# Moving the gates' bias sums from VectorE to GpSimd, and reordering the start of the modulated block

## The chip, the cores and the metric

One Trainium2 chip, 8 cores. Every core runs the same program on two of the sixteen batches; no core talks to another. The time of a run is the device time in microseconds (us) of the slowest core. A profiled execution also has a span, from the first to the last instruction of one core, which is a little shorter than its time.

PE is TensorE (PEld its weight loads), DVE is VectorE, ACT is ScalarE, POOL is GpSimd, SP the engine that issues most of the DMAs.

## What is computed

Two residual blocks on x of 16 batches x 128 x 256, in float32, cut to what matters here:

```python
x = x + L0(x, cond, Wq, Wo)           # attention with 8 heads over the 256 columns, masked by cond
ada = cond @ ada_w + ada_b            # 6 x 256 numbers per batch
shift1, scale1, gate1, shift2, scale2, gate2 = split(ada, 6)
x1 = ln(x) * (1 + scale1) + shift1
q, k, v = split(x1 @ qkv_w + qkv_b)   # 16 heads of 128
y = softmax(q k^T / sqrt(128)) v
x_ = x + gate1 * (y @ out_w + out_b)
x2 = ln(x_) * (1 + scale2) + shift2
x_ = x_ + gate2 * (gelu(x2 @ ffn_w1 + b1) @ ffn_w2 + b2)
x = x + x_
```

## The kernel before

**Stages.** A core holds its two batches (b = 0, 1) with 128 rows or columns on the partitions. The first block (L0) runs up to about 24 us. Its last steps overlap the start of the second block (24 to 42 us): the ada rows, the first layer norm, the modulation, and the projections of units 0 and 1. Then a loop over steps j = 0 to 7 works through the 16 heads in units of two. A unit's weights come as one DMA of four pieces of 512 columns (q, k, v and a share of out_w). The feed-forward part follows from about 97 us.

**Split products.** From unit 2 on, a weight piece is split in a high half (a cast by ACT for even pieces, by DVE for odd ones: `high`) and a low half (a subtraction by POOL: `low`). PE multiplies three terms (`products`, L291). PE's `project` and `values` wait for POOL's counter `pool_lo`.

**Order.** Each engine has one queue, written out by hand, and waits on semaphores; nothing is reordered. What matters around the change:

- PE, after the last two `shift` calls: `turn(2)` (transposes of L0's third group, L479), `ada_rows` (16 matmul instructions, L500), `weigh(3)`, `turn_ada` (three transposes, L510), `turn_rows(0, 0)` (batch 0's normalised rows, L528), `turn(3)`, `turn_context(1)` (L486). Then `first_queries` (L597), `project_context(1)` (L492), the rest of the first queries and keys of batch 0 (L605), `first_values(0, (0,))` (three products, L619), `turn_rows(0, 1)`, the other three value products, `attend(0)` (scores, L651), and, after ACT's modulation of batch 1, its queries, keys and values. Then the loop: `values`, `weigh_values`, `project` of queries and of keys, `turn_probs` (L658), `result`, `attend`.
- DVE, at the start of the second block: layer norm of batch 0, `contexts(2)`, `modulations` (three small operations, L992 to L997, then `contexts(3)`), the copy of the context of batch 1 (L1045, released by `turn_context(1)`, releases `project_context(1)`), `split_rows(0)`, `add_context(1)` and the layer norm of batch 1. Then `keys` (L1064), `values` (L1084), `largest` (L1088), `split_rows(1)`, `add_gate(0)`, `normal_probs(0)` (L1093, L1096), `add_gate(1)`, `keys` of batch 1. In the loop each step has `largest`, two `high` casts (L942), `normal_probs` (the normalising multiply, L1096), `values`, `outputs` (L1101), `keys` and `turned` (L1106).
- ACT: the copy of the ada rows out of PSUM (L860), `modulate` (L816: two activations for a batch; the first of batch 0 releases `first_queries`), the exponents of the probabilities, the even `high` casts.
- POOL: low halves unit by unit (L349). After those of unit 3 stands `residual(0)`, after those of unit 4 `residual(1)`: gate x out_b (L357), plus X (L361), into `res1`. It waits for DVE's counter `dve_p` of normalised steps. At the end POOL makes `gate2 * b2` (L408).
- SP: after the first four units' weights it waits for the ada rows, writes those of the gates to DRAM (`gate_rows`), reads them back to all partitions (`gate`, four DMAs, L334), and goes on with the weights of units 4 to 9, each behind POOL's low halves of the unit four earlier.

`add_gate(g)` adds the gates' part of ada_b (in `row`) to `gate` in place, for both batches at once: 128 x 512.

Of the kernel before, what the change touches and what calls it, by code (L numbers as in the profile page):

```python
# [22 lines left out]
ALU = mybir.AluOpType  # L23
# [76 lines left out]
ADA_COLS = 6 * DIM // ADA_BLOCKS  # L100
ADA_TURNS = ADA_COLS // P

# [10 lines left out]
def build(nc, x, cond, first, small, rows, ada_w, weights, out):  # L113
# [8 lines left out]
    with top:  # L122
# [37 lines left out]
        gate = sb("gate", [P, NB, 2 * DIM])  # L160
        qb_s = sb("qb_s", [P, H])
        xn = sb("xn", [P, NB, DIM])
        ln = [Norm(sem, sb, b) for b in range(NB)]
# [37 lines left out]
        def out_bank(j):  # L201
# [23 lines left out]
        pool_cond, pe_rest, act_ol, dve_mod = sem("pool_cond"), sem("pe_rest"), sem("act_ol"), sem("dve_mod")  # L225
        act_half, l_back = sem("act_half"), sem("l_back")
        gate_rows = nc.dram_tensor("gate_rows", (3 * NB, DIM), F32, kind="Internal").ap()
        pe_ada, act_ada, pe_adaT, dve_ada, dve_qb, l_gate, dve_gate, pool_r1, pool_r2, pool_yg = (sem(n) for n in (
            "pe_ada", "act_ada", "pe_adaT", "dve_ada", "dve_qb", "l_gate", "dve_gate", "pool_r1", "pool_r2", "pool_yg"))
        dve_xn, pe_xn, act_m, dve_mf, dve_m = (sem(n) for n in ("dve_xn", "pe_xn", "act_m", "dve_mf", "dve_m"))  # L230
# [71 lines left out]
        with nc.Block() as block:  # L302

            @block.sync
            def _(sp):
                def unit(i):
                    if i >= RAW_SLOTS:

                        before = i - RAW_SLOTS
                        sp.wait_ge(pool_lo, max(low_done(p) for p in range(PIECES * before, PIECES * (before + 1))  # L310
                                                if p in LOW_ORDER))
                        if before < WHOLE:
                            sp.wait_ge(pool_v, 2 * (before + 1))
# [12 lines left out]
                unit(2)  # L326
                sp.dma_start(row[:, :], rows.partition_broadcast(P)).then_inc(l_rows, 16)
                unit(3)
                sp.wait_ge(act_ada, 1)
                sp.dma_start(gate_rows[:, :], ada_s[HP::HP // NB, P:P + DIM]).then_inc(l_back, 16)  # L330
                sp.wait_ge(l_back, 16)
                for b in range(NB):
                    for g in range(2):
                        sp.dma_start(gate[:, b, g * DIM:(g + 1) * DIM],  # L334
                                     gate_rows[4 * g + b, :].partition_broadcast(P)).then_inc(l_gate, 16)
                for i in range(4, ALL_UNITS):
                    unit(i)
                for b in range(NB):
                    sp.wait_ge(dve_out, b + 1)
                    sp.dma_start(out[b], yt[:, b, :]).then_inc(stored, 16)  # L340
                sp.wait_ge(stored, 16 * NB)

            @block.gpsimd
            def _(pool):
                def low(p):
# [4 lines left out]
                                       ALU.subtract).then_inc(pool_lo, 1)  # L350

                def residual(b):

                    pool.wait_ge(dve_gate, 1)
                    pool.wait_ge(pe_oT, GROUPS)
                    pool.wait_ge(dve_p, b + 2)
                    pool.tensor_tensor(res1[:, b, :], gate[:, b, 0:DIM], row[:, OUT_B:OUT_B + DIM],  # L357
# [8 lines left out]
                for n in range(2, GROUPS):  # L366
# [6 lines left out]
                pool.tensor_copy(cond_w[:, :, :].rearrange("p k (b r) -> p k b r", b=NB),  # L373
                                 condT[:, :, :, None].to_broadcast([P, KT, NB, HP // NB])).then_inc(pool_cond, 1)
                for u in range(WHOLE):

# [10 lines left out]
                for i in range(EARLY, SPLIT_UNITS):  # L387
                    for p in range(i * PIECES, (i + 1) * PIECES):
                        if p == SPLIT_UNITS * PIECES - 1:
                            pool.wait_ge(dve_p, STEPS)  # L390
                        low(p)
                    if i - EARLY in range(NB):
                        residual(i - EARLY)

# [10 lines left out]
                second_residual(1)  # L405
                pool.wait_ge(dve_gate, 2)
                for b in range(NB):
# [8 lines left out]
            def _(pe):  # L416
# [77 lines left out]
                def ada_rows():  # L494

                    pe.wait_ge(pool_cond, 1)
                    pe.wait_ge(l_ada, 16)
                    for k in range(KT):
                        for c in range(ADA_BLOCKS):
                            last = nc.tensor.matmul(Ab[c * HP:(c + 1) * HP, 0:ADA_COLS],  # L500
                                                    cond_w[:, k, :],
                                                    adaw[:, k, c * ADA_COLS:(c + 1) * ADA_COLS], start=(k == 0),
                                                    stop=(k == KT - 1))
# [75 lines left out]
                shift(HEADS0 - 1)  # L579
                turn(GROUPS - 2)  # L580
                ada_rows()
                weigh(GROUPS - 1)
                turn_ada()
                turn_rows(0, 0)
                turn(GROUPS - 1)
                turn_context(1)

# [104 lines left out]
                for u in range(WHOLE):  # L692
                    raw_landed(pe, u)
                first_queries()
                project_context(1)
                project_whole(Qb, 0, 0, (1,)).then_inc(pe_q, 1)
                pe.wait_ge(dve_ada, 2)
                project_whole(Kb, 1, 0).then_inc(pe_k, 1)
                first_values(0, (0,))
                turn_rows(0, 1)  # L700
                first_values(0, (1,)).then_inc(pe_v, 1)
                attend(0)
# [97 lines left out]
            def _(act):  # L800
# [10 lines left out]
                def modulate(use, b, shift, scale):  # L811

                    act.wait_ge(dve_ada, 3)
                    act.wait_ge(pe_xn, NB * use + b + 1)
# [118 lines left out]
            def _(dve):  # L933
# [41 lines left out]

                def add_gate(g):
                    dve.wait_ge(l_gate, 16 * 2 * NB)
                    at = (G1, G2)[g]
                    w = gate[:, :, g * DIM:(g + 1) * DIM]
                    dve.tensor_tensor(w, w, row[:, None, at:at + DIM].to_broadcast([P, NB, DIM]), ALU.add).then_inc(dve_gate, 1)  # L980

                def add_context(b):
# [3 lines left out]
                def modulations():  # L986

                    dve.wait_ge(pe_adaT, 1)
                    turned = Abt[:, 0:ADA_COLS].rearrange("p (q h e b r) -> p h e q b r", q=ADA_TURNS, h=2, e=2, b=NB)
                    by_half = ada[:, :, :].rearrange("p (h m) b -> p h m b", h=2)  # L990
                    bias = sml[:, S_ADAB:S_ADAB + 8].rearrange("p (h m) -> p h m", h=2)
# [156 lines left out]
                def add_attention(b):  # L1148
                    dve.wait_ge(dve_gate, 1)
                    dve.wait_ge(pe_yb, b + 1)  # L1150
# [12 lines left out]
                def finish(b):  # L1163
                    dve.wait_ge(pe_f2, b + 1)
                    dve.wait_ge(pool_r2, NB + b + 1)
                    dve.tensor_tensor(yt[:, b, :], Fb[b][:, 0:DIM], gate[:, b, DIM:2 * DIM], ALU.mult).then_inc(dve_yt, 1)
# [123 lines left out]
```

## Time and profile before

| | |
|---|---|
| runs | 117.48 us median of 3 (115.65 to 128.51) |
| the profiled execution | 115.72 us; span of its slowest core 113.9 us |
| spans of the 8 cores | 113.1 to 113.9 us |
| granted TensorE clock | 0.994 on core 0, 1.000 on the others |
| PE busy | 106.9 us (94% of the span) |
| DVE, ACT, POOL busy | 83.5, 57.5, 55.1 us |
| DMA | 15.07 MB, mean 132 GB/s |

The busy shares say which engine has much to do. Which one sets the end is told by the chain that ended last: it is followed back from the last instruction, at each step to what released it or to the instruction before it on its engine. The timeline gives each instruction's start and length and, in brackets, how long its engine was idle before it and what ended that. Matmuls are pipelined: the next one starts before the end of the last, so PE's pace is read from start to start.

### The profile page before, as it was taken

What the parts mean: (1) busy time and instruction counts of PE and PEld (TensorE: products, weight loads), DVE (VectorE), ACT (ScalarE), POOL (GpSimd) and SP (SyncE); (2) the same over time, 40 slices, a digit from 0 to 9 for tenths busy, and PEclk for the clock granted to TensorE, in tenths of its full rate; (3) what the DMA queues carried; (4) which work ended last, traced back from release to release, by engine and by line L of the source; (5) the groups of instructions that cost most, each with busy time, mean ns of one, the idle gap of its engine ahead of it and who ended that gap; (6) DMA issues with size and microseconds to landing.
All of it is one profiled execution on the core that took longest, in us unless ns stands there. A gap on an engine that the chain in (4) does not pass through costs nothing.

```text
span 113.9 us, 2362 instructions; the slowest of 8 cores (113.1 to 113.9 us)
## 1 busy us (share of the span) xinstructions
PE 106.9 (94%) x887; PEld 95.0 (83%) x887; DVE 83.5 (73%) x177; ACT 57.5 (51%) x166; POOL 55.1 (48%) x57
## 2 busy tenths in 40 slices
PE   7999999997999979999999999999999998899980
PEld 3767566565989979999999999999999987899970
DVE  3467856976869995697986977849866977872771
ACT  4305754766644941661653635617626843573700
POOL 3000466000048689979689479098291221189100
PEclk9999999999999999999999999999999999999997
DMA  3799999994050089999192190000000000000002
GB/s 98 172 328 302 340 302 332 408 306 178 17 158 12 0 262 285 282 293 288 69 285 89 23 305 40 6 0 0 0 0 0 6 0 0 6 6 3 0 17 75
DMA packets 3322, 15.07 MB, mean 132 GB/s; under 512 B 359, under 2 KB 1645, under 8 KB 1902
## 3 DMA queue, kind: packets, MB, share of 16 engines
q1 hardware_dynamic: 3166, 14.78, 41.4%
q10 hardware_dynamic: 144, 0.14, 0.4%
q8 instruction: 7, 0.11, 0.4%
q14 instruction: 5, 0.04, 0.1%
HBM read 14.65 MB, written 0.27 MB: 131 GB/s over the span
## 4 chain that ended last, share of the span: by engine, by line
PE 81%; DVE 12%; issue 2%; ACT 2%; DVEq 0%; ACTq 0%
PE bank L291 33%; PE bank L768 6%; PE bank L668 6%; PE bank L651 5%; PE bank L437 4%; PE bank L464 3%; PE bank L658 3%; DVE mx L960 3%; PE bank L449 3%; PE bank L423 2%; PE bank L605 2%; PE bank L541 2%; DVE V L1096 2%; PE bank L519 1%; PE bank L500 1%
## 5 line engine op out<-in xcount | busy, mean ns | idle before, releaser
L349 POOL TENSOR_TENSOR w_lo<-raw,w_hi 128x512 fp32r<-128x512 f32 x21 | 26.8, 1301 | 21.0 <-DVE xn L1231 13.0
L880 ACT ACTIVATE V<-bank,nm 128x128 f32<-128x128 f32 x32 | 11.3, 366 | 20.5 <-DVE nm L1088 20.5
L349 POOL TENSOR_TENSOR last_lo<-raw,last_hi 128x512 fp32r<-128x512 f32 x9 | 13.0, 1452 | 6.2 <-DVE V L1096 4.8
L291 PE MATMUL bank<-mod_hi,w_hi 128*128 128x256 f32 x48 | 14.0, 292 | 0.6 <-DVE K L1064 0.6
L291 PE MATMUL bank<-mod_hi,w_lo 128*128 128x256 f32 x48 | 13.5, 281 | 0.0
L291 PE MATMUL bank<-mod_lo,w_hi 128*128 128x256 f32 x48 | 13.5, 281 | 0.0
L960 DVE TENSOR_REDUCE mx<-bank 128x2 fp32r<-128x512 f32 x16 | 10.0, 683 | 3.9 <-PE bank L437 3.9
L836 ACT ACTIVATE pt<-bank 128x512 f32<-128x512 f32 x16 | 8.5, 597 | 8.3 <-PE bank L449 8.2
L291 PE MATMUL bank<-last_hi,q_hi 128*128 128x256 f32 x56 | 10.9, 293 | 0.0
L873 ACT ACTIVATE Q<-bank,qb_s 128x256 f32<-128x256 f32 (+1 forms) x20 | 7.4, 435 | 6.1 <-PE bank L291 5.2
L1088 DVE TENSOR_REDUCE nm<-bank 128x4 f32<-128x512 f32 x8 | 5.5, 692 | 6.4 <-PE bank L651 6.3
L291 PEld LDWEIGHTS bank<-mod_hi,w_hi 128*128 128x128 f32 x48 | 9.0, 188 | 0.9 <-DVE K L1064 0.9
L291 PEld LDWEIGHTS bank<-mod_hi,w_lo 128*128 128x128 f32 x48 | 9.1, 189 | 0.0
L291 PEld LDWEIGHTS bank<-mod_lo,w_hi 128*128 128x128 f32 x48 | 9.0, 188 | 0.0
L291 PEld LDWEIGHTS bank<-last_hi,q_hi 128*128 128x128 f32 x56 | 8.5, 189 | 0.3 <-DVE q_hi L1101 0.2
L668 PE MATMUL bank<-mask,V 128*128 128x128 f32 x64 | 8.6, 278 | 0.2
L809 ACT CAST w_hi<-raw 128x512 fp32r<-128x512 f32 x15 | 8.5, 623 | 0.0
L651 PE MATMUL bank<-K,Q 128*128 128x128 f32 x64 | 8.4, 274 | 0.0
L668 PEld LDWEIGHTS bank<-mask,V 128*128 128x128 f32 x64 | 7.8, 191 | 0.6 <-DVE mask L1106 0.6
L768 PE MATMUL bank<-xm,raw 128*128 128x128 f32 x64 | 7.5, 276 | 0.7 <-ACT xm L816 0.7
L768 PEld LDWEIGHTS bank<-xm,raw 128*128 128x128 f32 x64 | 7.3, 192 | 0.9 <-issue 0.9
L651 PEld LDWEIGHTS bank<-K,Q 128*128 128x128 f32 x64 | 7.9, 191 | 0.1
(148 smaller groups left out, 275.4 us busy)
## 6 DMA issues: line engine op xcount, KB each, us to landing
raw<-in_weights SPq DMA_DIRECT2D x10, 1024.0 KB, 9.4
adaw<-in_ada_w SPq DMA_DIRECT2D x1, 1536.0 KB, 8.7
row<-in_rows SPq DMA_DIRECT2D x1, 1536.0 KB, 20.5
gate<-gate_rows SPq DMA_DIRECT2D x4, 128.0 KB, 3.2
X<-in_x SPq DMA_DIRECT2D x2, 128.0 KB, 2.9
out<-ctxT SPq DMA_DIRECT2D x2, 128.0 KB, 1.9
fst<-in_first ACTq DMA_DIRECT2D x1, 132.0 KB, 2.1
sml<-in_small SPq DMA_DIRECT2D x1, 90.0 KB, 9.5
```

The costliest lines, as they stand in the source:

```text
L291: last = nc.tensor.matmul(bank, l(k), r(k), start=(start and i == 0), stop=(stop and i == len(terms) - 1))
L349: pool.tensor_tensor(low_of(unit, c0, PIECE), raw_piece(p), high_of(unit, c0, PIECE).bitcast(F32), ALU.subtract).then_inc(pool_lo, 1)
L437: last = nc.tensor.matmul(ring[(4 * n + h) % RING0][:, kt * DIM:(kt + 1) * DIM], k_rows[r, n, kt * P:(kt + 1) * P], q_rows[r, n, 0:DIM], s ...
L651: last = nc.tensor.matmul(score_bank(j)[:, i * T:(i + 1) * T], Q[:, u % KEPT, i % UH, b, :], K[:, u % KEPT, i % UH, b, :], start=True, sto ...
L668: last = nc.tensor.matmul(out_bank(j)[:, i * T:(i + 1) * T], V[:, u % KEPT, b, i % UH * DH:(i % UH + 1) * DH], pT[:, i, :], start=(i == 0 ...
L768: last = nc.tensor.matmul(Hb[n % len(Hb)][:, c % 2 * T:(c % 2 + 1) * T], raw_of(W1_UNIT, k * MLP + c * P, P), mod[:, k, one[b]], start=(k ...
L809: nc.scalar.copy(high_of(unit, c0, PIECE), raw_piece(p)).then_inc(act_hi, 1)
L836: nc.scalar.activation(pt[:, n % 2, h // 2, h % 2, :], ring[i % RING0][:, :], ACT.Exp, scale=DK ** -0.5).then_inc(act_exp, 1)
L873: last = nc.scalar.activation(dst, Qb[:, i * n:(i + 1) * n], ACT.Identity, bias=qb_s[:, h:h + 1], scale=SC)
L880: last = nc.scalar.activation(probs[:, j % 2, i, :], score_bank(j)[:, i * T:(i + 1) * T], ACT.Exp, bias=nm[:, j % 2, i:i + 1], accum_out=s ...
L960: dve.tensor_reduce(mx[:, i % RING0, :], ring[i % RING0][:, :].rearrange("p (k q) -> p k q", k=2), AX_X, ALU.max, negate=True).then_inc(dv ...
L1088: dve.tensor_reduce(nm[:, j % 2, :], score_bank(j)[:, :].rearrange("p (i k) -> p i k", k=T), AX_X, ALU.max, negate=True).then_inc(dve_mx, 1)
```

## The change

In words:

- The two `add_gate` operations leave DVE. POOL has `bias_gate`: `residual(b)` begins with the sum for the first gate of its batch (128 x 256), and one operation for the second gate of both batches (128 x 512) stands after the low halves of unit 7. The residuals move from behind units 3 and 4 to behind units 5 and 6, and wait for two more normalised steps (`dve_p` b + 4).
- The columns of the ada rows are dealt to the four row blocks so that each has a shift, a scale and a gate tile of 128. `turn_ada` then transposes two tiles and not three; the gate tile is the third. The gates' DMAs follow that layout (the same number of them).
- `modulations` has two operations that do not depend on each other: shift plus bias, and RSTD_SCALE x scale plus a bias (`scale_b`) that POOL makes beforehand, right after the copies of cond.
- PE: `ada_rows` comes directly behind the shifts; `turn(2)` moves behind `turn_rows(0, 0)`; `turn_context(1)` moves behind `first_queries`; `turn_rows(0, 1)` moves behind all six value products of batch 0. On DVE `contexts(2)` moves behind the modulations.

```diff
-ADA_TURNS = ADA_COLS // P
+ADA_TILES = ADA_COLS // P
+ADA_TURNS = ADA_TILES - 1
@@ SP
-                sp.dma_start(gate_rows[:, :], ada_s[HP::HP // NB, P:P + DIM]).then_inc(l_back, 16)
+                sp.dma_start(gate_rows.rearrange("g e b c -> (g e b) c"), ada_s[0::HP // NB, 2 * P:3 * P]).then_inc(l_back, 16)
@@ POOL
+                def bias_gate(batches, g):
+                    w = gate[:, batches, g * DIM:(g + 1) * DIM]
+                    at = (G1, G2)[g]
+                    n = batches.stop - batches.start
+                    pool.tensor_tensor(w, w, row[:, None, at:at + DIM].to_broadcast([P, n, DIM]), ALU.add).then_inc(pool_gate, 1)
                 def residual(b):
-                    pool.wait_ge(dve_gate, 1)
+                    pool.wait_ge(l_gate, 16 * 2 * NB)
                     pool.wait_ge(pe_oT, GROUPS)
-                    pool.wait_ge(dve_p, b + 2)
+                    pool.wait_ge(dve_p, b + 4)
+                    bias_gate(slice(b, b + 1), 0)
+                    pool.wait_ge(pool_gate, b + 1)
@@ POOL, after the copies of cond
+                pool.tensor_scalar(scale_b[:, :, :], sml[:, S_ADAB:S_ADAB + 8].rearrange("p (g q e) -> p g q e", g=2, q=2)[:, :, 1],
+                                   1.0, RSTD_SCALE, ALU.add, ALU.mult).then_inc(pool_scale, 1)
@@ POOL, after the low halves of unit i
-                    if i - EARLY in range(NB):
-                        residual(i - EARLY)
+                    if i in (5, 6):
+                        residual(i - 5)
+                    if i == UNITS - 1:
+                        bias_gate(slice(0, NB), 1)
@@ PE, ada_rows
+                    tiles = adaw[:, :, :].rearrange("p k (g q e c) -> p k g e q c", g=2, q=ADA_TILES, e=2)
-                                                    adaw[:, k, c * ADA_COLS:(c + 1) * ADA_COLS], start=(k == 0),
+                                                    cond_w[:, k, :], tiles[:, k, c // 2, c % 2], start=(k == 0),
@@ PE
                 shift(HEADS0 - 1)
-                turn(GROUPS - 2)
                 ada_rows()
                 weigh(GROUPS - 1)
                 turn_ada()
                 turn_rows(0, 0)
+                turn(GROUPS - 2)
                 turn(GROUPS - 1)
-                turn_context(1)
...
                 first_queries()
+                turn_context(1)
                 project_context(1)
...
                 first_values(0, (0,))
+                first_values(0, (1,)).then_inc(pe_v, 1)
                 turn_rows(0, 1)
-                first_values(0, (1,)).then_inc(pe_v, 1)
                 attend(0)
@@ ACT, modulate
-                    act.wait_ge(dve_ada, 3)
+                    act.wait_ge(dve_ada, 2)
@@ DVE, modulations
-                    dve.tensor_tensor(by_half[:, :, 0:3, :], turned[:, :, 0, :, :, 0],
-                                      bias[:, :, 0:3, None].to_broadcast([P, 2, 3, NB]), ALU.add).then_inc(dve_ada, 1)
-                    dve.tensor_tensor(by_half[:, :, 3, :], turned[:, :, 1, 0, :, 0],
-                                      bias[:, :, 3, None].to_broadcast([P, 2, NB]), ALU.add).then_inc(dve_ada, 1)
-                    dve.wait_ge(dve_ada, 2)
-                    dve.tensor_scalar(by_half[:, :, 2:4, :], by_half[:, :, 2:4, :], 1.0, RSTD_SCALE, ALU.add,
-                                      ALU.mult).then_inc(dve_ada, 1)
+                    dve.tensor_tensor(by_use[:, :, 0], turned[:, :, 0, :, :, 0],
+                                      bias[:, :, 0, :, None].to_broadcast([P, 2, 2, NB]), ALU.add).then_inc(dve_ada, 1)
+                    dve.wait_ge(pool_scale, 1)
+                    dve.scalar_tensor_tensor(by_use[:, :, 1], turned[:, :, 1, :, :, 0], RSTD_SCALE,
+                                             scale_b[:, :, :, None].to_broadcast([P, 2, 2, NB]), ALU.mult,
+                                             ALU.add).then_inc(dve_ada, 1)
+                    contexts(2)
                     contexts(3)
@@ DVE
-                contexts(2)
                 dve.wait_ge(l_small, 16)
                 modulations()
...
                 split_rows(1)
-                add_gate(0)
                 normal_probs(0)
-                add_gate(1)
                 keys((0, 1), 1)
@@ DVE, add_attention and finish: they wait for pool_gate in place of dve_gate
```

## Rows read from the trace of the kernel before

**Rows 1.** The page, part 4: the chain that ended last, by engine.

```profile
PE 81%; DVE 12%; issue 2%; ACT 2%; DVEq 0%; ACTq 0%
```

**Rows 2.** The chain in order of time: start us, length us, engine, tile, line, count.

```profile
23.75 0.33 PE bank L479 x2
...
33.29 0.69 PE bank L619 x3
...
58.39 1.62 PE bank L291 x12
...
74.54 1.41 PE bank L291 x12
```

**Rows 3.** Timeline, 39 to 44 us: start, length, engine, line, operation, out<-in, [idle before <-releaser].

```profile
39.28 3.11 POOL L349 TENSOR_TENSOR last_lo<-raw,last_hi 128x512 fp32r<-128x512 f32 x2 [0.28 <-ACT last_hi L809]
...
39.48 1.78 DVE L980 TENSOR_TENSOR gate<-gate,row 128x512 f32<-128x512 f32 x1
...
39.68 0.28 PE L291 MATMUL bank<-mod_hi,w_hi 128*128 128x256 f32 x1
...
41.18 0.68 DVE L1064 TENSOR_TENSOR K<-bank,sml 128x512 f32<-128x512 f32 x1
...
41.91 0.39 PE L291 MATMUL bank<-mod_hi,w_hi 128*128 128x256 f32 x1 [0.65 <-DVE K L1064]
...
43.44 0.60 PE L658 MATMUL bank<-fst,V 128*128 128x128 f32 x4
```

**Rows 4.** Timeline, 26 to 30 us: ada transposes to the context's projection.

```profile
26.29 0.55 PE L510 MATMUL bank<-fst,ada_s 128*128 128x128 f32 x3
...
27.22 0.17 DVE L997 TENSOR_SCALAR ada<-ada 128x8 f32<-128x8 f32 x1
...
27.43 0.81 ACT L816 ACTIVATE xm<-bank,ada 128x128 f32<-128x128 f32 x2 [0.62 <-DVE ada L997]
...
28.20 1.06 PE L597 MATMUL bank<-xm,raw 128*128 128x128 f32 x8
28.40 0.42 DVE L1045 COPY ctxT<-bank 128x256 f32<-128x256 f32 x1 [0.45 <-PE bank L486]
...
29.09 0.60 PE L492 MATMUL bank<-ctxT,sml 128*128 128x256 f32 x2
```

**Rows 5.** Timeline, 33 to 36 us: batch 1's modulation and the queries behind it.

```profile
33.39 0.81 ACT L816 ACTIVATE xm<-bank,ada 128x128 f32<-128x128 f32 x2 [1.57 <-PE bank L528]
...
34.71 1.50 PE L605 MATMUL bank<-xm,raw 128*128 128x128 f32 x12
```

**Rows 6.** Timeline of GpSimd, 49 to 92 us.

```profile
49.02 0.74 POOL L357 TENSOR_TENSOR oT<-gate,row 128x256 f32<-128x256 f32 x1 [0.84 <-DVE V L1096]
...
66.09 3.77 POOL L349 TENSOR_TENSOR w_lo<-raw,w_hi 128x512 fp32r<-128x512 f32 x3 [2.04 <-ACT w_hi L809]
...
74.14 3.77 POOL L349 TENSOR_TENSOR w_lo<-raw,w_hi 128x512 fp32r<-128x512 f32 x3 [2.86 <-ACT w_hi L809]
77.86 1.46 POOL L349 TENSOR_TENSOR last_lo<-raw,last_hi 128x512 fp32r<-128x512 f32 x1
...
90.54 1.30 POOL L349 TENSOR_TENSOR last_lo<-raw,last_hi 128x512 fp32r<-128x512 f32 x1 [4.75 <-DVE V L1096]
```

**Rows 7.** Timeline of VectorE, 64 to 83 us.

```profile
64.45 0.69 DVE L1096 TENSOR_TENSOR V<-V,rinv 128x512 f32<-128x512 f32 x1
...
71.69 0.69 DVE L1096 TENSOR_TENSOR V<-V,rinv 128x512 f32<-128x512 f32 x1
...
78.11 1.50 DVE L942 CAST last_hi<-raw 128x512 fp32r<-128x512 f32 x1
...
79.73 0.69 DVE L1096 TENSOR_TENSOR V<-V,rinv 128x512 f32<-128x512 f32 x1
...
82.02 0.69 DVE L1064 TENSOR_TENSOR K<-bank,sml 128x512 f32<-128x512 f32 x1 [0.40 <-PE bank L291]
```

**Rows 8.** Timeline of TensorE, 82 to 84 us: the scores of step 6.

```profile
82.96 1.05 PE L651 MATMUL bank<-K,Q 128*128 128x128 f32 x8
```

More of the change, by code:

```diff
@@ L161, in build @@
         qb_s = sb("qb_s", [P, H])
+        scale_b = sb("scale_b", [P, 2, 2])
         xn = sb("xn", [P, NB, DIM])
@@ L225, in build @@
         pool_cond, pe_rest, act_ol, dve_mod = sem("pool_cond"), sem("pe_rest"), sem("act_ol"), sem("dve_mod")
[L226 to L229, printed above, removed]
+        act_half, l_back, pool_scale = sem("act_half"), sem("l_back"), sem("pool_scale")
+        gate_rows = nc.dram_tensor("gate_rows", (2, 2, NB, P), F32, kind="Internal").ap()
+        pe_ada, act_ada, pe_adaT, dve_ada, dve_qb, l_gate, pool_gate, pool_r1, pool_r2, pool_yg = (sem(n) for n in (
+            "pe_ada", "act_ada", "pe_adaT", "dve_ada", "dve_qb", "l_gate", "pool_gate", "pool_r1", "pool_r2", "pool_yg"))
         dve_xn, pe_xn, act_m, dve_mf, dve_m = (sem(n) for n in ("dve_xn", "pe_xn", "act_m", "dve_mf", "dve_m"))
@@ L333, in _ @@
                     for g in range(2):
-                        sp.dma_start(gate[:, b, g * DIM:(g + 1) * DIM],
-                                     gate_rows[4 * g + b, :].partition_broadcast(P)).then_inc(l_gate, 16)
+                        sp.dma_start(gate[:, b, g * DIM:(g + 1) * DIM].rearrange("p (e c) -> p e c", e=2),
+                                     gate_rows[g, :, b, :].partition_broadcast(P)).then_inc(l_gate, 16)
                 for i in range(4, ALL_UNITS):
@@ L405, in _ @@
                 second_residual(1)
-                pool.wait_ge(dve_gate, 2)
+                pool.wait_ge(pool_gate, NB + 1)
                 for b in range(NB):
@@ L497, in ada_rows @@
                     pe.wait_ge(l_ada, 16)
+                    tiles = adaw[:, :, :].rearrange("p k (g q e c) -> p k g e q c", g=2, q=ADA_TILES, e=2)
                     for k in range(KT):
                         for c in range(ADA_BLOCKS):
-                            last = nc.tensor.matmul(Ab[c * HP:(c + 1) * HP, 0:ADA_COLS],
-                                                    cond_w[:, k, :],
-                                                    adaw[:, k, c * ADA_COLS:(c + 1) * ADA_COLS], start=(k == 0),
+                            last = nc.tensor.matmul(Ab[c * HP:(c + 1) * HP, 0:ADA_COLS].rearrange("r (q c) -> r q c", c=P),
+                                                    cond_w[:, k, :], tiles[:, k, c // 2, c % 2], start=(k == 0),
                                                     stop=(k == KT - 1))
@@ L974, in contexts @@
                                       ALU.mult).then_inc(dve_ctx, 1)
[L976 to L980, printed above, removed]
                 def add_context(b):
@@ L988, in modulations @@
                     dve.wait_ge(pe_adaT, 1)
-                    turned = Abt[:, 0:ADA_COLS].rearrange("p (q h e b r) -> p h e q b r", q=ADA_TURNS, h=2, e=2, b=NB)
-                    by_half = ada[:, :, :].rearrange("p (h m) b -> p h m b", h=2)
-                    bias = sml[:, S_ADAB:S_ADAB + 8].rearrange("p (h m) -> p h m", h=2)
-                    dve.tensor_tensor(by_half[:, :, 0:3, :], turned[:, :, 0, :, :, 0],
-                                      bias[:, :, 0:3, None].to_broadcast([P, 2, 3, NB]), ALU.add).then_inc(dve_ada, 1)
-                    dve.tensor_tensor(by_half[:, :, 3, :], turned[:, :, 1, 0, :, 0],
-                                      bias[:, :, 3, None].to_broadcast([P, 2, NB]), ALU.add).then_inc(dve_ada, 1)
-                    dve.wait_ge(dve_ada, 2)
-                    dve.tensor_scalar(by_half[:, :, 2:4, :], by_half[:, :, 2:4, :], 1.0, RSTD_SCALE, ALU.add,
-                                      ALU.mult).then_inc(dve_ada, 1)
+                    turned = Abt[:, 0:ADA_TURNS * P].rearrange("p (q g e b r) -> p g q e b r", q=ADA_TURNS, g=2, e=2, b=NB)
+                    by_use = ada[:, :, :].rearrange("p (g q e) b -> p g q e b", g=2, q=2)
+                    bias = sml[:, S_ADAB:S_ADAB + 8].rearrange("p (g q e) -> p g q e", g=2, q=2)
+                    dve.tensor_tensor(by_use[:, :, 0], turned[:, :, 0, :, :, 0],
[5 more added lines that the diff above has]
+                    contexts(2)
                     contexts(3)
@@ L1148, in add_attention @@
                 def add_attention(b):
-                    dve.wait_ge(dve_gate, 1)
+                    dve.wait_ge(pool_gate, b + 1)
                     dve.wait_ge(pe_yb, b + 1)
@@ L1164, in finish @@
                     dve.wait_ge(pe_f2, b + 1)
+                    dve.wait_ge(pool_gate, NB + 1)
                     dve.wait_ge(pool_r2, NB + b + 1)
```

## The prediction

> **What bounds the kernel now.** I read the page first: the chain that ended last lies on PE for 81% of the span and on DVE for 12% [rows 1]. So a cheaper operation on another engine pays only where PE waits for it. The chain in order of time then shows where that is. From 41.9 to 83 us PE runs one product behind the other, apart from two `result` places of twelve products, of which one is listed: it takes 1.62 us where the next of the kind takes 1.41 [rows 2]. PE waits 0.2 there for DVE's `outputs`. The change touches the stretch in front (24 to 42 us) and, through GpSimd's queue, the loop.
>
> In front of 42 us the timeline has one plain stall. PE has the query products of unit 2 from 39.68 and could start its key products 1.41 us later, but starts them at 41.91, released by DVE's K [rows 3]. K stood behind `add_gate(1)`, which took 1.78 us: GpSimd ran two operations from 39.28 to 42.39, and DVE's add had to sit out the first. The turn of probabilities behind these products starts at 43.44; without a wait 39.68 + 2 x 1.41 = 42.50 would do. That wait is worth 0.94 us.
>
> I work in the old trace's times; a shift of all engines alike changes no wait.
>
> **Part 1, the adds off DVE.** Both adds leave DVE's queue, so K can start where `add_gate(1)` stood, at 39.48 at the latest, and ends by 40.2; PE wants it at 41.1. Gain: 0.94.
>
> **Part 2, the front.** `turn(2)` ahead of the ada rows was 0.33 of the chain [rows 2]. Three ada transposes took 0.55 us [rows 4]; eight 128-column products start 0.89 apart from first to next (28.20 to 29.09), 0.11 each, so the third transpose is 0.11. The third modulation operation is 0.17 long [rows 4]; the two left are of like size (the new one has three operands: 0.15 to 0.22), so I count 0.15. ScalarE's modulation of batch 0 moves from 27.43 to 27.43 - 0.59 = 26.84. Its first half (0.40) releases the first queries, at about 27.4 in place of 28.20.
>
> This 0.8 is not kept. Before, the context of batch 1 was turned ahead of the first queries, and DVE's copy (28.40, 0.42 long) lay under them. Now it goes behind: queries end at 27.4 + 0.89 = 28.3, two transposes need 0.4, the copy 0.42, so the projection starts at 29.17, against 29.09 before [rows 4], and PE has nothing between. A first product behind an idle stretch also takes 0.39 in place of 0.28 [rows 3]. I take 0.18 later. Bounds: 0 (the copy's end as before) and 0.4 (if `contexts(2)`, now behind the modulations, makes the turn late; by 0.5 each for the two contexts it ends at 27.85, so it has 0.4 to spare). The strided read of the ada weights changes no count of instructions; I count nothing, and up to 0.2 in the bounds.
>
> **Part 3, row transposes later.** `turn_rows(0, 1)` goes behind three products, 0.69 in the chain [rows 2]. ScalarE's modulation of batch 1 started at 33.39 and took 0.81 [rows 5]; it now starts at 33.39 + 0.18 + 0.69 = 34.26 and ends at 35.07. PE's queries of batch 1 want it and started at 34.71 [rows 5], right behind the scores; now about 35.2 with a tenth from ScalarE to PE. Total lateness 0.5, of which 0.32 is this part's. Bounds: 0.1 and 0.5. What is late behind it is only PE's own queue, as far as the products at 39.68.
>
> Parts 1 to 3: -0.94 + 0.18 + 0.32 = -0.44.
>
> **Part 4, GpSimd in the loop.** One 128x256 operation takes 0.74 [rows 6]; with the added sum a residual is three of them, 2.4 with its own waits between, and the sum for the second gate is one 128x512 (1.26, a third of 3.77). The scale rows made early fall into GpSimd's long wait for weights and cost nothing; the l_gate wait is long satisfied, as the gates land long before. SP's next weights wait for the last low half of older units and are three units ahead, so nothing queues behind GpSimd there.
>
> What matters is who meets whom. DVE's cast at 78.11 took 1.50: GpSimd's operation ended at 77.86 + 1.46 = 79.32 and the cast 0.29 later [rows 6, 7]. The gate's add, like the normalising multiply a two-input operation of 512 columns, ended at 41.26, some 0.5 behind the first of GpSimd's two there (39.28 + 1.46) [rows 3]. So a multiply that meets one should end about 0.55 behind it. The residuals no longer stand ahead of the low halves of units 4 and 5, which come up to 0.8 earlier. So do the casts, the multiply and `outputs` behind them, and the two waits go: 0.21 at the listed one [rows 2], I count 0.18 for the other, -0.39 in all.
>
> The price comes two steps later. The multiply of step 3 (64.45, now up to 0.8 earlier) ends at 64.4; residual 0 runs to 66.9; the low halves of unit 6 start then, not at 66.09 [rows 6], and end at 72.3. The multiply of step 4 (71.69 before) meets the last one and ends at 72.9, not 72.38; `outputs` behind it makes PE's result wait 0.2 (bounds 0 and 0.3). Residual 1 then runs to 75.5, the low halves of unit 7 start there, not at 74.14, and end at 80.9. The multiply of step 5 found GpSimd free at 79.73; now it sits out the last operation and ends at 81.45, not 80.42. Two operations of 0.6 follow, so K of unit 7 starts at 82.6, not 82.02 [rows 7], and ends at 83.3. PE's scores of step 6 started at 82.96 [rows 8], and PE is 0.2 early by then: it waits 0.5 (bounds: 0, if DVE catches an earlier gap; 1.1, if one more operation of 1.26 comes between). Behind them the chain goes through DVE and ScalarE, so this is paid in full. The second gate's sum (1.26) comes after that multiply; its cover is GpSimd's idle 4.75 before 90.54 [rows 6], of which it takes under 1; were the cover gone, it would push the next multiply, on the chain, by as much as it is late.
>
> **The lock.** In the rows the waiting DVE instruction goes in at the first gap between two GpSimd operations: 79.32, then 0.29 [rows 6, 7]. The Trainium skill, "SBUF — State Buffer", section "Summary: rules for kernel authors", says that a DVE operation with two SBUF inputs and a GpSimd operation that reads SBUF exclude each other fully, and that the later to issue waits for the earlier to finish. It speaks against giving GpSimd more to do beside DVE. Read literally, GpSimd's next operation, queued earlier, might pass the waiting DVE; the sum would then be the third rival's 116.9, by the rows it is 115.6.
>
> **The sum.** The profiled execution took 115.72 (span 113.9). 115.72 - 0.44 - 0.39 + 0.2 + 0.5 = 115.59, so **115.6**. The times shown have a median of 117.48, 1.8 above that execution, and the lowest is 115.65; a median after may stand as high above its own profile.
>
> **Rivals.**
> - *No late meeting.* GpSimd's queue falls so that the multiply of step 5 gets its gap and K is in time. For it: 0.4 us of GpSimd's phase decides which gap DVE gets. Against it: the low halves of unit 7 must end at 80 or earlier. 115.6 - 0.2 - 0.5 = 114.9.
> - *The wait was not the adds.* K at 41.18 would be released by something else, so PE waits on as before. For it: K's own row names no releaser. Against: the add's row ends exactly there [rows 3]. 115.6 + 0.94 = 116.5.
> - *Slower: GpSimd passes DVE once more.* Place: the multiply of step 5 against the low halves of unit 7. Price: one operation more, 1.26, on the chain: 116.9. It decides as soon as the multiply ends after 82.2. For it: four operations stand back to back; against: in the rows DVE always took the next gap.
> - *The front is kept.* If the projection of the context did not wait, parts 2 and 3 would cost nothing: 115.6 - 0.5 = 115.1. Against: copy and projection depend on each other, with no PE work between.
>
> **How the numbers follow.** Forecast 0.47 (own range 115.0 to 116.3: the part bounds 0.3 up or down about the sum, taken together), no late meeting 0.20, one operation more 0.14, wait not the adds 0.06, front kept 0.06; 0.07 for what I have not seen. All named cases lie within 2% of 115.72 (113.4 to 118.0), about what a measurement of this kernel can tell from no change. So within 2%: 0.93 from the cases, less a little for the spread of a median, 0.91; the rest 0.04 faster and 0.05 slower. The lower end is 114.6 (no late meeting and the smaller bounds of part 3); the upper end takes in 116.9 and a median that stands 1.8 above the sum: 117.5.
>
> **What would show it.** Right: no add on DVE and K's row about 39 to 40; PE's key products of unit 2 behind the query products with no idle; first queries near 27.4, then an idle PE of about 0.5 before the context's projection; the row transposes behind six value products and an idle 0.3 before batch 1's queries; results of steps 1 and 2 at 1.41; the multiply of step 5 at about 1.7 instead of 0.69 and a scores row of step 6 that waits for K. Wrong: a multiply of step 5 of 0.69 (no late meeting), an idle PE before the key products of unit 2 (the wait was not the adds), or one before unit 6's or 7's products on GpSimd's low halves.

## The result, and the profile after

The changed kernel takes 116.74 us (median of 6; 116.42 to 118.48) where the one before, run beside it, takes 115.61: a ratio of 1.0079, 95% interval 1.0048 to 1.011. The forecast of 115.6 was a gain of 0.1; it became a loss of 0.9 by the ratio (the medians lie 1.1 apart, the lowest times 0.9). In some executions of most kernels single cores take 1.5 to 2 us longer, in a few those of one die 10; so ratios and spans leave out executions over 1.5% above the fastest of their kernel, and the table of the experiments gives the lowest time too.

The page of the changed kernel (busy time; the chain by engine):

```profile
PE 107.7 (94%) x886; PEld 95.4 (83%) x886; DVE 82.8 (72%) x174; ACT 57.5 (50%) x166; POOL 58.0 (50%) x61
PE 74%; DVE 16%; ACT 3%; DMA 2%; issue 2%; SPq 0%; DVEq 0%; ACTq 0%
```

DVE is busy 0.7 less and POOL 2.9 more. Yet DVE's share of the chain grew from 12% to 16% [rows 1]. Taking work off an engine did not take the engine off the path.

The timeline of PE, core 3, in the front:

```profile
27.69 1.13 PE L611 MATMUL bank<-xm,raw 128*128 128x128 f32 x8 [0.32 <-ACT xm L831]
29.55 0.70 PE L507 MATMUL bank<-ctxT,sml 128*128 128x256 f32 x2 [0.52 <-DVE ctxT L1053]
35.50 3.84 PE L619 MATMUL bank<-xm,raw 128*128 128x128 f32 x32
40.56 0.28 PE L293 MATMUL bank<-mod_hi,w_hi 128*128 128x256 f32 x1
43.43 0.60 PE L672 MATMUL bank<-fst,V 128*128 128x128 f32 x4
```

This core comes out of L0's last shifts 0.23 late: its ada rows start at 23.98 in the chain, where `turn(2)` started at 23.75 in the trace before [rows 2]. The 0.23 is taken off in the differences that follow. The first queries come 0.74 earlier than before and the context's projection 0.23 later [rows 4], batch 1's queries 0.56 later [rows 5], the query products of unit 2 0.65 later. These run on into the key products without a gap, and the turn of probabilities at 43.43 is 0.24 early [rows 3].

Then the timeline of DVE, same core, at steps 1 and 5:

```profile
48.15 1.26 DVE L1104 TENSOR_TENSOR V<-V,rinv 128x512 f32<-128x512 f32 x1
50.53 1.18 DVE L957 CAST last_hi<-raw 128x512 fp32r<-128x512 f32 x1
51.63 0.68 DVE L1072 TENSOR_TENSOR K<-bank,sml 128x512 f32<-128x512 f32 x1
...
80.56 1.58 DVE L1104 TENSOR_TENSOR V<-V,rinv 128x512 f32<-128x512 f32 x1
```

and that of POOL, which DVE meets there:

```profile
43.67 3.76 POOL L351 TENSOR_TENSOR w_lo<-raw,w_hi 128x512 fp32r<-128x512 f32 x3 [1.30 <-ACT w_hi L824]
47.38 1.48 POOL L351 TENSOR_TENSOR last_lo<-raw,last_hi 128x512 fp32r<-128x512 f32 x1
50.14 3.94 POOL L351 TENSOR_TENSOR w_lo<-raw,w_hi 128x512 fp32r<-128x512 f32 x3 [1.28 <-ACT w_hi L824]
...
80.11 1.47 POOL L351 TENSOR_TENSOR last_lo<-raw,last_hi 128x512 fp32r<-128x512 f32 x1
81.55 1.74 POOL L359 TENSOR_TENSOR gate<-gate,row 128x512 f32<-128x512 f32 x1
```

The same place in the trace before, POOL and then DVE (core 0):

```profile
42.80 3.94 POOL L349 TENSOR_TENSOR w_lo<-raw,w_hi 128x512 fp32r<-128x512 f32 x3 [0.41 <-ACT w_hi L809]
46.70 1.47 POOL L349 TENSOR_TENSOR last_lo<-raw,last_hi 128x512 fp32r<-128x512 f32 x1
...
48.15 0.69 DVE L1096 TENSOR_TENSOR V<-V,rinv 128x512 f32<-128x512 f32 x1
...
49.96 0.96 DVE L942 CAST last_hi<-raw 128x512 fp32r<-128x512 f32 x1
50.84 0.68 DVE L1064 TENSOR_TENSOR K<-bank,sml 128x512 f32<-128x512 f32 x1
```

The first three lines of each are the news, told in the traces' own times. In the trace before, POOL's low halves of unit 3 ran from 42.80 to 48.17, and the multiply of step 1 went in at 48.15, just as they ended, and took 0.69. Now they start 0.87 later (0.64 without this core's 0.23), behind ACT's cast, and the last ends at 48.86; the multiply, ready at the same 48.15, sits it out (+0.57). The low halves of unit 4 start at 50.14, no longer behind `residual(0)`, and the cast at 50.53 meets their first one (+0.22 on 0.96). So K of unit 3 starts 0.79 later than the 50.84 of before. The last lines of the change's two views are step 5, where the forecast placed the meeting.

What PE makes of it, in the chain of core 3 in order of time (start, length, what):

```profile
52.46 1.13 PE bank L665 x8
53.59 1.44 PE bank L293 x12
...
55.92 2.87 PE bank L293 x24
...
59.23 1.41 PE bank L293 x12
...
67.17 1.41 PE bank L293 x12
...
75.11 1.47 PE bank L293 x12
...
84.08 1.13 PE bank L665 x8
```

And in the chain of the kernel before (scores of step 2, a group of 24, scores of step 6):

```profile
51.92 0.89 PE bank L651 x8
...
55.11 2.84 PE bank L291 x24
...
83.13 0.91 PE bank L651 x8
```

PE's wait for K in the change (total, times, longest):

```profile
PE bank L665 <- DVE K L1072: 0.8, 2, 0.5
```

The scores of steps 2 and 6 each wait for K and, started from idle, take 1.13 instead of 0.89 and 0.91. Read at four points of the two chains, in the traces' own times:

| point | before | after | difference |
|---|---|---|---|
| turn of probabilities of step 0 starts | 43.60 | 43.59 | -0.01 |
| scores of step 2 end | 52.81 | 53.59 | +0.78 |
| scores of step 5 end | 76.84 | 77.49 | +0.65 |
| scores of step 6 end | 84.04 | 85.21 | +1.17 |

So step 1 costs 0.79 and step 5 some 0.5. Between them the two `result` waits are gone (1.41 each, -0.39), `result` of step 3 waits a little (1.47), and something small comes in: every group of 24 split products takes 2.87 instead of 2.84 and every value group of 12 takes 1.44 instead of 1.41, 0.18 in three steps.

### The profile page after: what moved, and what is told of

Read it like the earlier page. It is cut to its first block, busy times and chain, and to the rows that moved or that the text cites. A ratio compares the mean times of both kernels' runs of the same rounds, so it can differ in the third digit from the quotient of the medians.

```text
span 115.0 us, 2361 instructions; the slowest of 8 cores (114.0 to 115.0 us)
## 1 busy us (share of the span) xinstructions
PE 107.7 (94%) x886; PEld 95.4 (83%) x886; DVE 82.8 (72%) x174; ACT 57.5 (50%) x166; POOL 58.0 (50%) x61
## 4 chain that ended last, share of the span: by engine, by line
PE 74%; DVE 16%; ACT 3%; DMA 2%; issue 2%; SPq 0%; DVEq 0%; ACTq 0%
PE bank L293 26%; PE bank L783 6%; PE bank L665 6%; PE bank L619 6%; PE bank L682 5%; PE bank L452 4%; PE bank L479 3%; DVE mx L975 3%; PE bank L464 3%; PE bank L438 3%; DVE V L1104 2%; PE bank L633 2%; DMA X<-in_x 2%; DVE last_hi L957 2%; PE bank L672 2%
## 5 line engine op out<-in xcount | busy, mean ns | idle before, releaser
L351 POOL TENSOR_TENSOR last_lo<-raw,last_hi 128x512 fp32r<-128x512 f32 x9 | 12.5, 1390 | 6.0 <-DVE V L1104 4.7
L1104 DVE TENSOR_TENSOR V<-V,rinv 128x512 f32<-128x512 f32 x8 | 7.9, 986 | 0.3
```

The costliest lines, as they stand in the source:

```text
L351: pool.tensor_tensor(low_of(unit, c0, PIECE), raw_piece(p), high_of(unit, c0, PIECE).bitcast(F32), ALU.subtract).then_inc(pool_lo, 1)
L1104: dve.tensor_tensor(w, w, rinv[:, j % 2, :, None].to_broadcast([P, 4, T]), ALU.mult).then_inc(dve_p, 1)
```

## The experiments

Each ratio is against the kernel before, run on the same chip; its lowest time was 115.42 to 115.56 there and 115.48 beside the change, so lowest times compare to about 0.1. Spans are medians over executions of the median core, with that of the kernel before beside it. The last column leaves out what a core brings along from L0: the time from the start of PE's last shifts to the end of the span, median over the 8 cores of the profiled execution; the kernel before has 91.15.

| kernel | ratio (95%) | lowest us | span us (before) | shifts to end us |
|---|---|---|---|---|
| the change | 1.008 (1.005 to 1.011) | 116.42 | 114.45 | 92.07 |
| w_early | 0.994 (0.987 to 1.000) | 115.59 | 113.65 (113.55) | 91.30 |
| w_late | 1.005 (0.998 to 1.012) | 116.08 | 114.05 (113.55) | 91.62 |
| both | 0.999 (0.994 to 1.005) | 115.19 | 113.35 (113.55) | 90.85 |
| rows_back | 1.003 (0.998 to 1.009) | 116.19 | 114.20 (113.55) | 91.76 |
| ctx_back | 1.006 (1.001 to 1.010) | 116.15 | 114.20 (113.50) | 91.75 |
| pool_only | 1.001 (0.994 to 1.008) | 115.78 | 113.72 (113.55) | 91.15 |
| front_only | 1.014 (1.006 to 1.022) | 116.99 | 114.30 (113.55) | 91.66 |
| pool_both | 0.989 (0.983 to 0.995) | 114.34 | 112.30 (113.55) | 89.87 |
| best_front | 0.988 (0.982 to 0.993) | 114.41 | 112.47 (113.55) | 90.13 |
| pad_only | 1.003 (0.997 to 1.010) | 115.74 | 113.80 (113.50) | 91.22 |
| after_last | 1.005 (1.001 to 1.009) | 116.10 | 114.25 (113.50) | 91.84 |
| best_last | 0.984 (0.976 to 0.992) | 114.10 | 112.15 (113.50) | 89.73 |

The theory is that the loss is two meetings of DVE with GpSimd's last low half of a unit, at steps 1 and 5, and that the front gives part of its gain back. The rival is that the meetings only show where something else is late.

**The two meetings.** Nothing is taken away: GpSimd is told to let DVE's multiply go first.

```diff
 # w_early: changed kernel, ahead of low(p)
+                        if p == EARLY * PIECES + 3:
+                            pool.wait_ge(dve_p, 2)
 # w_late: changed kernel, ahead of low(p); the second gate's sum also moves
+                        if p == UNITS * PIECES - 1:
+                            pool.wait_ge(dve_p, STEPS - 2)
...
-                    if i == UNITS - 1:
+                    if i == SPLIT_UNITS - 1:
                         bias_gate(slice(0, NB), 1)
```

> The changed kernel (about 116.7 us) with one wait more: GpSimd holds the last low half of unit 3 back until VectorE has normalised step 1. Theory (meetings of GpSimd and VectorE): the multiply of step 1 goes from 1.26 to 0.69 us, K of unit 3 comes 0.8 earlier, the scores of step 2 no longer wait (0.5 us and a restart), 115.9 to 116.2 us. Rival (the late front is the whole loss, the loop only follows): a wait more on GpSimd brings nothing, 116.7 us or more.

> The changed kernel with GpSimd's last low half of unit 7 held back until VectorE has normalised step 5, and the sum for the second gate moved behind the last low half of unit 8. Theory (meetings): the multiply of step 5 goes from 1.58 to 0.69 us, K of unit 7 is in time, the scores of step 6 do not wait: 0.5 less, 116.1 to 116.3 us. Rival (late front): 116.7 us or more.

The timeline of DVE in w_early, core 0, at step 1:

```profile
47.23 0.69 DVE L1106 TENSOR_TENSOR V<-V,rinv 128x512 f32<-128x512 f32 x1
49.51 0.68 DVE L1074 TENSOR_TENSOR K<-bank,sml 128x512 f32<-128x512 f32 x1
```

The timeline of POOL there, the held low half:

```profile
48.00 1.30 POOL L351 TENSOR_TENSOR last_lo<-raw,last_hi 128x512 fp32r<-128x512 f32 x1 [1.48 <-DVE V L1106]
```

The chain there, the scores of step 2:

```profile
51.04 0.89 PE bank L667 x8
```

The multiply takes 0.69, K starts 2.28 behind the multiply's start (3.48 in the change), and the scores run at 0.89 without a wait. The lowest time is 0.83 under the change and the last column 0.77, the price read from step 1 (0.79). Step 5 is as it was: its multiply takes 1.58.

w_late, core 0, the chain at both places:

```profile
52.16 1.13 PE bank L667 x8
...
83.52 0.89 PE bank L667 x8
```

Here the early scores still wait and the late ones don't. The lowest time is 0.34 under the change, the span 0.4 and the last column 0.45, a little less than the 0.5 read from the chain. What the wait and the moved sum each have of it was not separated. Each effect is shown in its place, and the kernel with both waits adds them up: 1.23 under the change at the lowest, where 0.83 and 0.34 were had singly; by the last column 1.22 for 0.77 and 0.45. That w_early, where nothing but this wait differs, has the 0.77 speaks against the rival.

> The changed kernel with both waits: GpSimd's last low half of unit 3 waits for step 1 to be normalised, its last low half of unit 7 for step 5, and the second gate's sum stands behind unit 8. Theory (meetings of GpSimd and VectorE at steps 1 and 5): what each wait gave alone adds up, 116.7 - 0.85 - 0.5, so 115.2 to 115.5 us, no scores that wait for K. Rival (the two are one loss, seen at two places): no less than the better of the two alone, 115.8 us.

**The front.** Two of its moves undone in the changed kernel, one at a time.

```diff
 # rows_back
+                turn_rows(0, 1)
                 first_values(0, (1,)).then_inc(pe_v, 1)
-                turn_rows(0, 1)
 # ctx_back
                 turn(GROUPS - 1)
+                turn_context(1)
...
                 first_queries()
-                turn_context(1)
```

> The changed kernel with part 3 undone: the row transposes of batch 1 stand between the two groups of three value products again. Theory (meetings) and the rival (late front) agree that batch 1's queries start 0.2 to 0.3 earlier (35.5 to about 35.25); by the rival that is most of what is to be had back, by the theory the waits of the scores of steps 2 and 6 stay: 116.4 to 116.6 us.

> The changed kernel with the context of batch 1 turned ahead of the first queries again, all else as changed. Theory: the first queries start later (contexts(3) ends at about 27.9, so 28.2 in place of 27.7), but PE has no idle between the turn and the projection (0.5 and a restart before), so the keys of batch 0 start 0.3 earlier; the waits of the scores stay: 116.3 to 116.5 us. Rival (the early first queries are worth more than the idle): 116.7 us or more.

The chain of rows_back, core 0 (ada transposes, batch 1's queries, scores of step 2):

```profile
26.14 0.38 PE bank L525 x2
...
35.24 3.57 PE bank L619 x32
...
51.94 1.13 PE bank L665 x8
```

The chain of ctx_back, core 0:

```profile
25.93 0.37 PE bank L525 x2
...
34.81 3.84 PE bank L620 x32
```

With the rows early, batch 1's queries run at 3.57 behind the scores, without the idle ahead of them that makes 3.84. With the context turned early, these queries come 8.88 behind the ada transposes instead of 9.16 (35.50 - 26.34 in the change). Their end comes 12.67 and 12.72 behind the ada transposes, 13.00 in the change. Each gives back about 0.3 us there, and 0.2 to 0.3 in time and span. In both the scores of step 2 still wait (1.13 in ctx_back too): neither move is what makes that meeting.

**The halves of the change.** pool_only is the kernel before with the gates' sums on GpSimd and the residuals one unit later; front_only has the new order in front with both sums left on DVE. pool_both is pool_only with the two waits and the moved sum shown above.

```diff
 # pool_only: kernel before; in residual(b) the same lines change as in the change itself
-                add_gate(0)
...
-                add_gate(1)
...
-                    if i - EARLY in range(NB):
-                        residual(i - EARLY)
+                    if i in (5, 6):
+                        residual(i - 5)
+                    if i == UNITS - 1:
+                        bias_gate(slice(0, NB), 1)
```

> The kernel before with only the gate sums moved to GpSimd, in the changed kernel's places (residuals behind units 5 and 6, second gate behind unit 7); the front is as before. Theory (meetings): PE and VectorE come 0.9 earlier out of the front, but GpSimd's low halves of unit 3 do not, so the multiply of step 1 meets the last of them and K of unit 3 is late, and step 5 costs its 0.5: 115.3 to 115.7 us, the multiply of step 1 over 1 us. Rival (late front): without the new front the 0.9 is kept, 114.9 us or less.

> The kernel before with only the new front (layout of the ada rows, two transposes, two modulation operations, the new places of the transposes); the gate sums stay on VectorE, the residuals behind units 3 and 4. Theory: the front is late by 0.5 to 0.65 us where batch 1's queries start, and K behind the adds follows with 0.4 to 0.6: 116.0 to 116.2 us. Rival (the new front gains by itself, the loss is the sums' alone): 115.2 us or less.

> The kernel before with only the gate sums on GpSimd and both waits; the front is as before. Theory: without the two meetings the 0.9 us of the removed wait is kept, and so are the two waits of results: 114.4 to 114.9 us. Rival (the sums on GpSimd cost about what they save, wherever they stand): 115.3 us or more.

The timeline of DVE in pool_only, core 0, the multiply of step 1:

```profile
47.11 1.30 DVE L1101 TENSOR_TENSOR V<-V,rinv 128x512 f32<-128x512 f32 x1
```

The timeline of POOL there, the last low half of unit 3:

```profile
46.39 1.47 POOL L349 TENSOR_TENSOR last_lo<-raw,last_hi 128x512 fp32r<-128x512 f32 x1
```

The chain of pool_only, core 0, the scores of steps 2 and 6:

```profile
51.40 1.13 PE bank L662 x8
...
82.90 1.14 PE bank L662 x8
```

And the same in pool_both, core 0:

```profile
50.91 0.89 PE bank L666 x8
...
81.87 0.91 PE bank L666 x8
```

pool_only has the old front and meets GpSimd at both places all the same. Its multiply of step 1 is ready 1.04 earlier than before (47.11 for 48.15), its last low half ends only 0.31 earlier (47.86 for 48.17); 0.12 of each is this core's own, which left L0's shifts that much earlier. The 0.94 gained at the adds is gone by step 6, whose scores end at 84.04, as before. With the two waits it is 1.1% faster than before. So the meetings come with the adds' removal and GpSimd's new order, which were not tried apart; the front is not needed for them, and in front_only, which has the front alone, the multiplies of steps 1 and 5 take 0.69 on every core.

front_only is 0.5 slower by the last column and 0.75 in span: the front by itself costs, with the adds' wait kept. Its lowest time of 116.99 lies 0.8 above the range expected, and the profiled execution shows a second thing, here the timeline of DVE on core 6 and then on core 7:

```profile
38.81 1.22 DVE L984 TENSOR_TENSOR gate<-gate,row 128x512 f32<-128x512 f32 x1 [1.16 <-DMA gate<-gate_rows]
```

```profile
38.51 0.87 DVE L984 TENSOR_TENSOR gate<-gate,row 128x512 f32<-128x512 f32 x1 [1.51 <-DMA gate<-gate_rows]
```

On these two cores the first add waits 1.16 and 1.51 us for the gates, and their spans are 116.0 and 115.4; on the six others it waits 0.2 or less, and their spans are 113.8 to 114.3. So in this execution the time, which is the slowest core's, holds more than the front's order, and the ratio of 1.014 is no price of that order. By the page of each kernel's slowest core the gates' DMAs land 6.4 us after issue here (core 6), 5.7 in the change, 4.9 in pool_only and 3.2 before. Whether the new layout of the ada weights makes them slower stays open, since pool_only has the old one.

**A version with the old front.** best_front is `both` with rows, context turn and `contexts(2)` back in their old places and `turn(2)` behind `weigh(3)`, ahead of the ada transposes; ada rows first, the two ada transposes and two modulation operations stay.

```diff
 # best_front: kernel both, besides rows_back and ctx_back
+                turn(GROUPS - 2)
...
-                turn(GROUPS - 2)
...
-                    contexts(2)
...
+                contexts(2)
```

> The changed kernel with both waits, and a front in which the ada rows stay first and the two transposes and two modulation operations stay, but the context of batch 1 is turned ahead of the first queries again, the third group behind the weighing, and the row transposes stand between the value products. Theory: DVE's copy of the context lies under the first queries again, so their gain (about 0.3 us, the third group's transposes being back in front of the ada transposes) is kept to the end, on top of the version with the old front and both waits: 114.1 to 114.5 us. Rival (the front's gain is given back in any order): 114.6 us or more.

At 114.41 it is level with pool_both (114.34), and 0.78 under `both`. Its median of 114.60 lies at the rival's bound, so that the front's gain does not show here. Rows and context turn gave 0.2 to 0.3 each by themselves; what `turn(2)` and `contexts(2)` share in the rest wasn't tried singly and stays open. Its split products still took 2.87. That pointed at where their operands lie: the change declares `scale_b`, 16 bytes on each partition, ahead of `mod_hi` and `mod_lo`, which hold one side of them.

**The operands' place.** An unused buffer of that size in the kernel before; and `scale_b` declared last, behind `taken`, in the changed kernel and in best_front.

```diff
 # pad_only: kernel before, behind qb_s
+        pad = sb("pad", [P, 2, 2])
 # after_last, best_last
-        scale_b = sb("scale_b", [P, 2, 2])
...
+        scale_b = sb("scale_b", [P, 2, 2])
```

> The kernel before with nothing but an unused buffer of 16 bytes per partition, declared where the changed kernel declares scale_b (behind qb_s), so that all later buffers lie elsewhere. Theory (place of the operands): 24 products of queries and keys take 2.87 in place of 2.84 us and 12 of values 1.44 in place of 1.41, as in every kernel so far that has scale_b there; six steps of each make 0.3 to 0.4 us: 115.9 to 116.1 us. Rival (the 0.03 come from the new layout of the ada rows or from timing): 2.84 and 1.41, 115.6 to 115.7 us.

> The changed kernel with scale_b declared last, so that every other buffer lies where it lay before the change. Theory (place): 2.84 and 1.41 again, 116.7 - 0.35 = 116.3 to 116.4 us; the waits of the scores stay. Rival: 2.87 and 1.44, 116.7 us.

> The version with both waits and the mended front, with scale_b declared last. Theory (place): it was level with the version with the old front (114.45) because it lost 0.35 to the place of its operands; 114.6 - 0.35, so 114.1 to 114.4 us. Rival (the front's gain is given back elsewhere): 114.5 us or more.

The chain of pad_only, core 0, a group of 24, `result` of step 1 and a value group of 12:

```profile
55.38 2.87 PE bank L292 x24
...
58.70 1.50 PE bank L292 x12
...
61.09 1.43 PE bank L292 x12
```

The chain of after_last, core 0, a group of 24, a value group and `result` of step 3:

```profile
55.73 2.84 PE bank L293 x24
...
61.30 1.41 PE bank L293 x12
...
74.76 1.54 PE bank L293 x12
```

The chain of best_last, core 0, the scores of step 2:

```profile
50.93 0.89 PE bank L670 x8
```

The buffer alone makes 2.87 of 2.84 and the move takes it back, on all eight cores. By the last column that is worth less than I expected of pad_only and after_last, 0.07 and 0.23 where 0.3 to 0.4 was counted, and the ratios cannot tell 0.3 from nothing. The traces show where most of it went: waits for DVE took it up. In pad_only the two `result` places that wait before take 1.50 and 1.52 instead of 1.62 and 1.59, in after_last that of step 3 takes 1.54 where the change has 1.47. Between best_front and best_last, where the scores do not wait, the place is worth 0.40.

best_last is the fastest kernel of all: 114.10 at the lowest against 116.42 for the change, ratio 0.984 to the kernel before, from three executions. It is 0.24 under pool_both at the lowest and 0.14 by the last column, for the 0.26 counted for the saved transpose and operation; the intervals of the two ratios overlap, so that this gain is not shown.

## Why the prediction was wrong

- **Part 1 was right.** K of unit 2 runs at 39.38 and PE's key products stand directly behind its query products. The rival *the wait was not the adds* falls.
- **Part 2 was right in kind.** ScalarE's modulation came 0.57 earlier (0.59 forecast) and the first queries 0.74 (0.8). The gain was lost to the copy of the context, as worked out; the projection was 0.23 late where 0.08 was counted (the terms named there make 29.12 and not 29.17), and the products behind it 0.34 where 0.18 was. *The front is kept* falls; ctx_back shows the price.
- **Part 3 was right in kind, its size a little low.** Batch 1's queries were 0.56 late (0.5), the products of unit 2 0.65 late (0.5). Parts 1 to 3 came to -0.24 instead of -0.44.
- **The step that failed is the sentence ahead of Part 1**, "a shift of all engines alike changes no wait", and with it Part 4's view that a meeting comes only "two steps later". The shift was not alike. PE and DVE came out of the front 0.24 early because a wait was gone, while GpSimd's low halves of unit 3 came 0.64 late. Nor did Part 3's "only PE's own queue" hold for what is late behind it: ACT copies the queries of unit 2 when PE has them (42.19, 41.30 before), its cast for unit 3 follows (42.92, 42.03 before), and the low halves wait for that cast. Before, the multiply of step 1 went in just as they ended. I counted the earlier casts, multiply and `outputs` as gains alone, and looked for GpSimd in their way only where a residual had moved. The term left out is +0.79; w_early takes it back by holding GpSimd there and nothing else, and pool_only shows multiply and low halves moving by different amounts (0.92 and 0.19) without the new front.
- **Part 4's own terms held, but for one.** The two waits brought -0.21 and -0.18; `result` of step 3 lost 0.06 (0.2 forecast); the multiply of step 5 took 1.58 (1.7) and the scores of step 6 came some 0.5 later (0.5). *No late meeting* falls.
- **The lock.** At 80.56 DVE's multiply waits for a GpSimd operation that ends at 81.58, and itself ends at 82.14, 0.56 behind it, near the half microsecond that [rows 3] gave. GpSimd's next operation, started at 81.55, takes 1.74 where the sum was put at 1.26. The rule of the Trainium skill, "SBUF — State Buffer", section "Summary: rules for kernel authors", that the two exclude each other, agrees with these rows: 1.26 and 1.58 beside a low half, 0.69 where it is held back. That GpSimd passes a waiting DVE was seen at neither meeting, so the third rival falls.
- **Not foreseen at all:** the operands' place, 0.18 by the chain. pad_only shows the pace; in time it brings less there, as waits take it up.

Together: -0.24 + 0.79 - 0.39 + 0.06 + 0.5 + 0.2 = +0.9, which is what was measured, by the ratio and by the last column of the table (92.07 - 91.15).

## What to carry to other kernels

When a wait is removed, don't shift the whole trace: list which engines come early and which hang on something that doesn't, and look at each operation that until now missed another by a few hundredths. Where DVE and GpSimd both work from SBUF, decide who goes first: one wait on GpSimd, the engine with time to spare, was worth 0.8 us here, and two of them turned a change that lost 0.8% into a kernel 1.1% faster than before once the front was left alone. Measure each half of a change by itself: here one was level and the other slower, and neither number told that the first held a gain of 1.1 us behind two meetings.

## What was not expected of the hardware

Sixteen bytes on each partition, inserted ahead of `mod_hi` and `mod_lo`, one side of the split products, change PE's pace: 24 products take 2.87 instead of 2.84 us and 12 take 1.44 instead of 1.41, at full granted clock, and 2.84 and 1.41 return when the bytes lie behind them. Why the place matters, no run here tells. The `result` groups, whose operands are declared ahead of the bytes and did not move, stay at 1.41 in pad_only where they do not wait.

In the chain a group of eight scores that follows an idle PE takes 1.13 instead of 0.89, and a group of 32 products 3.84 instead of 3.57, so a wait that the profile counts as 0.5 costs more than that. Read from start to start, from the last product ahead of the scores of step 2 to the first behind them, it is 1.65 in the change (51.69 to 53.34) and 0.93 before (51.64 to 52.57): 0.7.
